# Temporal dynamic convolution and quantised 3x3 convolution: the first chunk's own tap in VectorE operations per frame, with new instruction orders

**Profile.** The page is one execution under the profiler, slowest core; times in us unless marked ns, Lnnn a source line. Parts: engine busy times, 40 slices in busy tenths (PEclk is TensorE's granted clock), DMA queues, the critical chain, the costliest instruction groups (busy, mean ns, idle before and its releaser), DMA issues.

```text
span 100.7 us, 1925 instructions
## 1 busy us (share of the span) xinstructions
PE 92.9 (92%) x600; PEld 82.8 (82%) x603; DVE 79.6 (79%) x228; ACT 59.0 (59%) x153; POOL 62.8 (62%) x81
## 2 busy tenths in 40 slices
PE   5997998998599999999999999999999999999960
PEld 1345776484298999999999999999999999999950
DVE  1489999999988999999779986899879899322220
ACT  0400297798969879978690899353627638182000
POOL 5217665297098978899789799779977870410000
PEclk9999999999999999999999999999999999999999
DMA  2999940000000000202220022002010412220122
GB/s 31 301 332 377 336 138 3 7 0 0 0 0 3 3 7 0 80 0 86 80 80 0 7 80 80 3 0 85 31 50 0 137 32 80 83 83 24 59 80 80
DMA packets 8785, 7.19 MB, mean 71 GB/s; under 512 B 431, under 2 KB 8644, under 8 KB 8772
## 3 DMA queue, kind: packets, MB, share of 16 engines
q1 hardware_dynamic: 8592, 6.91, 21.7%
q10 hardware_dynamic: 180, 0.11, 0.4%
HBM read 3.81 MB, written 3.21 MB: 70 GB/s over the span
## 4 chain that ended last, share of the span: by engine, by line
PE 67%; DVE 18%; DMA 5%; POOL 3%; ACT 2%; issue 1%; SPq 0%; DVEq 0%; POOLq 0%
PE conv_ps L358 50%; PE tap_ps L348 9%; DVE st L998 6%; PE front_ps L317 5%; DMA x_sb<-in_x_dram 5%; POOL x_sb L868 3%; PE turn_ps L330 2%; DVE w_lo L1146 2%; DVE g_sb L1046 1%; ACT u_int L616 1%; PE turn_ps L299 1%; DVE rc L1068 1%; DVE x_sb L1096 1%; DVE front_ps L1073 1%; DVE parts L1080 1%
## 5 line engine op out<-in xcount | busy, mean ns | idle before, releaser
L358 PE MATMUL conv_ps<-q,w_hi 128*128 128x364 f32 (+1 forms) x144 | 48.7, 338 | 0.2 <-ACT q L626 0.2
L358 PE MATMUL conv_ps<-q,w_lo 128*128 128x364 f32 (+1 forms) x144 | 48.5, 337 | 0.0
L868 POOL TENSOR_TENSOR x_sb<-x_sb,prod 128x784 f32<-128x784 f32 (+3 forms) x26 | 38.6, 1486 | 6.5 <-DVE prod L1096 4.4
L358 PEld LDWEIGHTS conv_ps<-q,w_hi 128*128 128x128 f32 x144 | 27.3, 189 | 0.2 <-ACT q L626 0.2
L358 PEld LDWEIGHTS conv_ps<-q,w_lo 128*128 128x128 f32 x144 | 27.3, 189 | 0.0
L820 POOL TENSOR_TENSOR rstd<-ve,neg_half 128x4 f32<-128x4 f32 (+1 forms) x13 | 15.1, 1161 | 16.2 <-DVE ve L1034 16.2
L1096 DVE TENSOR_TENSOR prod<-g_sb,tap_ps 128x784 f32<-128x784 f32 (+3 forms) x28 | 22.0, 786 | 0.5 <-ACT tap_ps L635 0.2
L616 ACT ACTIVATE u_int<-x_sb,sh,scl 128x196 int32<-128x196 f32 x32 | 16.2, 557 | 7.3 <-POOL sh L837 7.3
L998 DVE BATCH_NORM_STATS2 st<-x_sb 128x6 f32<-128x392 f32 x32 | 17.4, 566 | 2.1 <-DMA x_sb<-in_x_dram 1.9
L1117 DVE SCALAR_TENSOR_TENSOR x_sb<-conv_ps,bias_mean,x_sb 128x196 f32<-128x196 f32 x32 | 11.8, 409 | 8.3 <-PE conv_ps L358 8.3
L348 PE MATMUL tap_ps<-rows,sel 128*128 128x392 f32 (+1 forms) x64 | 17.7, 355 | 0.3 <-issue 0.3
(11 more groups left out here) (72 smaller groups left out, 77.9 us busy)
## 6 DMA issues: line engine op xcount, KB each, us to landing
x_sb<-in_x_dram SPq DMA_DIRECT2D x8, 392.0 KB, 6.7
out_dram<-x_sb SPq DMA_DIRECT2D x15, 196.0 KB, 2.5
wc_raw<-in_L_conv_weight_dram SPq DMA_DIRECT2D x1, 576.0 KB, 6.8
out_dram<-x_sb SPq DMA_DIRECT2D x1, 98.0 KB, 1.9
out_dram<-x_sb ACTq DMA_DIRECT2D x1, 98.0 KB, 2.1
wd_raw<-in_L_conv_W_weight_dram ACTq DMA_DIRECT2D x1, 10.0 KB
delta_row<-in_L_conv_delta_dram ACTq DMA_DIRECT2D x1, 0.0 KB
coded_row<-in_L_conv_coded_dram ACTq DMA_DIRECT2D x1, 0.0 KB
```

The lines of the kernel that those rows point to most:

```text
L358: return pe.matmul(o, weights[:, dy * KS + dx, :], q[:, pair, r0 + dy - 1:r1 + dy - 1, c0 + 2 * (dx - 1):c1 + 2 * (dx - 1)], **flags)
L868: pool.tensor_tensor(xs, xs, product_buffer(c, j)[:, f * PX:CW], ALU.add).then_inc(added, 1)
```

**Timings so far.**

| | before |
| --- | --- |
| measured times, median of 3 (lowest, highest) | 106.86 us (102.02, 109.68) |
| the profiled execution: its time, its span | 102.44 us, 100.7 us |
| granted clock of TensorE in it | 1.0 |
| TensorE busy (matmuls) | 92.9 us, 92% |
| VectorE busy | 79.6 us, 79% |
| ScalarE busy | 59.0 us, 59% |
| GpSimd busy | 62.8 us, 62% |
| share of the chain that ended last: TensorE, VectorE, DMA, GpSimd, ScalarE | 67, 18, 5, 3, 2% |

**Reference program.**

```python
def L0(x, W_weight):        # x is _gn(x); H = 4 heads, K = 5 taps, T = 8 frames of a clip
    w_logits = jnp.einsum('tbc,oc->tbo', xt, W_weight).reshape(T, B, H, K)
    weights = jax.nn.softmax(w_logits, axis=-1)
    xpad = jnp.pad(xt, ((4, 0), (0, 0), (0, 0)))
    windows = jnp.stack([xpad[k:k + T] for k in range(K)], axis=-1)
    return einsum('tbhrk,tbhk->tbhr', windows, weights)

def L1(x, weight, bias, delta, coded):   # x is _gn(x)
    q = jnp.clip(jnp.round(xg / 2**delta), -n, n - 1.0) * 2**delta   # per 16 channels
    return conv2d(q, weight, 3x3, padding 1) + bias

x = x + L0(_gn(x), L0_conv_W_weight)
x = x + L1(_gn(x), L1_conv_weight, ...)
```

**Modification.** For chunk 0 alone, `own_tap` is left out: ScalarE's four operations (one a frame) that add the deviation to the own tap in PSUM are gone. In `product`, the own tap of chunk 0 becomes four VectorE operations, one a frame, each of which computes (tap + deviation) x normalised frame. It waits for the spread tap and for the first deviation instead of ScalarE's semaphore; the other chunks wait for a count lower by one. Beside this the order of calls on TensorE, ScalarE, GpSimd and VectorE is another from the beginning to the end. The `keep_warm` matmuls are placed anew (together one fewer); no other operation is added or dropped. The diff below is cut to the start of each list; behind it the lists differ in the same manner, and the last run of convolution matmuls is 64 long instead of 66.

```diff
--- before.py
+++ after.py
@@ -398,161 +398,154 @@
...
             spread_tap(0, 0)
             spread_tap(0, 1)
-            keep_warm(3, conv_ps[1][:])
+            count_fitting()
+            keep_warm(4, conv_ps[1][:])
+            moments(0, 3)
+            pe.wait_ge(general_ready, 1)
+            is_general = pe.value_load(general[:], min_val=0, max_val=1)
+            keep_warm(2, conv_ps[1][:])
             spread_tap(0, 2)
-            count_fitting()
-            keep_warm(2, conv_ps[1][:])
-            token_logits(2, 0, 1)
+            spread_tap(0, 3)
+            keep_warm(5, conv_ps[1][:])
+            token_logits(2, 0, 2)
+            keep_warm(1, conv_ps[1][:])
             turn_probabilities(1)
-            token_logits(2, 1, 2)
-            spread_tap(0, 3)
-            keep_warm(1, conv_ps[1][:])
-            token_logits(2, 2, 3)
-            keep_warm(1, conv_ps[1][:])
-            token_logits(2, 3, 4)
-            keep_warm(2, conv_ps[1][:])
+            token_logits(2, 2, 4)
             spread_tap(1, 0)
             moments(0, 4)
             keep_warm(1, conv_ps[1][:])
             spread_tap(1, 1)
-            pe.wait_ge(general_ready, 1)
-            is_general = pe.value_load(general[:], min_val=0, max_val=1)
+            moments(1, 0)
+            keep_warm(6, conv_ps[1][:])
+            token_logits(3, 0, 4)
+            spread_tap(1, 2)
+            spread_tap(1, 3)
             keep_warm(1, conv_ps[1][:])
-            moments(1, 0)
-            keep_warm(4, conv_ps[1][:])
-            spread_tap(1, 2)
-            token_logits(3, 0, 1)
             turn_probabilities(2)
-            token_logits(3, 1, 2)
-            spread_tap(1, 3)
-            token_logits(3, 2, 4)
             keep_warm(1, conv_ps[1][:])
+            convolve(4)
             spread_tap(2, 0)
             spread_tap(2, 1)
-            keep_warm(1, conv_ps[1][:])
-            convolve(8)
+            convolve(7)
...
@@ -648,117 +641,116 @@
...
             high_weights(0)
+            high_weights(1)
             high_parts(0)
-            normalise(1, 0, 4)
-            high_weights(1)
+            normalise(1, 0, 3)
+            high_weights(2)
+            normalise(1, 3, 4)
+            take_rows(0)
             squared_means(0, 3)
-            take_rows(0)
-            high_weights(2)
+            normalise(2, 0, 1)
+            exponentials(1)
+            normalise(2, 1, 2)
             mean_and_bias(0)
-            exponentials(1)
-            normalise(2, 0, 1)
-            own_tap(0, 0, 3)
+            normalise(2, 2, 4)
             high_parts(1)
-            own_tap(0, 3, 4)
-            normalise(2, 1, 3)
+            normalise(3, 0, 2)
+            mean_and_bias(1)
             take_rows(1)
-            normalise(2, 3, 4)
-            normalise(3, 0, 2)
             squared_means(0, 4)
             normalise(3, 2, 4)
-            own_tap(1, 0, 1)
+            squared_means(1, 0)
             exponentials(2)
-            own_tap(1, 1, 2)
-            normalise(4, 0, 1)
-            squared_means(1, 0)
-            own_tap(1, 2, 3)
-            normalise(4, 1, 2)
+            own_tap(1, 0, 4)
             high_parts(2)
-            own_tap(1, 3, 4)
-            normalise(4, 2, 3)
-            take_rows(2)
+            normalise(4, 0, 3)
...
@@ -870,27 +862,27 @@
...
             inverse_deviation(0, 0)
             shift(0, 0)
-            fixed_zeros()
             step_power()
             limit_power()
             inverse_deviation(0, 1)
+            fixed_zeros()
             shift(0, 1)
             selection()
             inverse_deviation(0, 2)
             shift(0, 2)
-            inverse_deviation(0, 3)
+            pool.wait_ge(general_ready, 1)
+            is_general = pool.value_load(general[:], min_val=0, max_val=1)
             add_tap(0, 0)
             add_tap(0, 2)
             add_tap(0, 3)
+            inverse_deviation(0, 3)
             shift(0, 3)
-            pool.wait_ge(general_ready, 1)
-            is_general = pool.value_load(general[:], min_val=0, max_val=1)
...
@@ -1089,10 +1081,18 @@
                 dst = images(cols(x1_sb, c) if j == FIRST[half(c)] else product_buffer(c, j)[:])
                 i = HB * ORDER[c] - PAD_L + k
                 frames = images(g_sb[:])[:, i + f:i + HB, :]
-                if k < PAD_L:
+                if k < PAD_L or c == 0:
                     dve.wait_ge(tap_ready, tap_count(c, j))
                 else:
-                    dve.wait_ge(own_ready, c + 1)
+                    dve.wait_ge(own_ready, c)
+                if k == PAD_L and c == 0:
+
+                    dve.wait_ge(std_ready, 1)
+                    for n in range(HB):
+                        op = dve.scalar_tensor_tensor(dst[:, n, :], tap_buffer(c, j)[:, n, 0:PX], column(std, c, n),
+                                                      frames[:, n, :], ALU.add, ALU.mult)
+                    op.then_inc(prod_ready, 1)
+                    return
                 dve.tensor_tensor(dst[:, f:HB, :], frames, tap_buffer(c, j)[:, f:HB, 0:PX],
                                   ALU.mult).then_inc(prod_ready, 1)
 
@@ -1152,24 +1152,23 @@
             averaging_matrix()
             statistics(0, 0, 0)
             statistics(0, 0, 1)
+            tap_weights()
             squared_means(0, 0)
-            tap_weights()
             expanded_rows()
             statistics(0, 1, 0)
             negative_mean(0, 0)
             negative_square(0, 0)
+            statistics(0, 1, 1)
             deviation_squares(0, 0)
             variance(0, 0)
-            statistics(0, 1, 1)
             statistics(0, 2, 0)
             statistics(0, 2, 1)
             negative_mean(0, 1)
-            normalise(0, 0, 2)
             small_columns()
             negative_square(0, 1)
-            normalise(0, 2, 3)
+            deviation(0)
             deviation_squares(0, 1)
-            normalise(0, 3, 4)
+            normalise(0, 0, 4)
             statistics(0, 3, 0)
             statistics(0, 3, 1)
             taps_maximum(0)
@@ -1180,168 +1179,167 @@
             negative_mean(0, 2)
             sum_reciprocal(0)
             negative_square(0, 2)
-            deviation(0)
+            statistics(0, 4, 1)
             probabilities(0)
+            low_weights(0)
             deviation_squares(0, 2)
-            statistics(0, 4, 1)
             low_parts(0)
-            low_weights(0)
             variance(0, 2)
+            low_weights(1)
             statistics(0, 5, 0)
             statistics(0, 5, 1)
+            low_weights(2)
             quantisation_constants()
             taps_maximum(1)
-            low_weights(1)
+            product(0, 0)
+            general_flag()
             shifted_logits(1)
-            low_weights(2)
+            product(0, 1)
+            taps_sum(1)
             negative_mean(0, 3)
-            deviation(1)
-            taps_sum(1)
+            sum_reciprocal(1)
+            statistics(0, 6, 0)
+            probabilities(1)
+            product(0, 2)
             negative_square(0, 3)
-            sum_reciprocal(1)
+            low_parts(1)
             deviation_squares(0, 3)
-            product(0, 0)
-            probabilities(1)
+            statistics(0, 6, 1)
             variance(0, 3)
-            statistics(0, 6, 0)
-            general_flag()
-            low_parts(1)
-            product(0, 1)
-            statistics(0, 6, 1)
-            product(0, 2)
+            product(0, 3)
             statistics(0, 7, 0)
             statistics(0, 7, 1)
+            statistics(1, 0, 0)
             taps_maximum(2)
-            product(0, 3)
+            statistics(1, 0, 1)
+            negative_mean(0, 4)
             shifted_logits(2)
-            product(1, 0)
-            negative_mean(0, 4)
-            statistics(1, 0, 0)
             negative_square(0, 4)
-            statistics(1, 0, 1)
             deviation_squares(0, 4)
+            deviation(1)
+            variance(0, 4)
             taps_sum(2)
-            variance(0, 4)
             sum_reciprocal(2)
-            probabilities(2)
             negative_mean(1, 0)
             negative_square(1, 0)
             deviation_squares(1, 0)
+            probabilities(2)
             variance(1, 0)
             low_parts(2)
+            product(1, 0)
+            deviation(2)
             product(1, 1)
...
```

More of the change, by code:

```diff
@@ L400, in _ @@
             pe.wait_ge(warm_ready, 1)
-            keep_warm(8, first_bank)
+            keep_warm(7, first_bank)
             tap_weight_transpose()
+            keep_warm(2, first_bank)
+            moments(0, 0)
+            keep_warm(2, first_bank)
+            small_transposes()
             keep_warm(1, first_bank)
-            moments(0, 0)
-            keep_warm(3, first_bank)
[L406 to L409, removed]
@@ L410, in _ @@
-            token_logits(0, 0, 2)
-            keep_warm(1, first_bank)
[L412 to L418, removed]
+            moments(0, 1)
```

(257 more changed lines are left out.)

95 lines of the change are left out of this document (31 added, 64 removed).

**Estimate beforehand.** TensorE bounds the kernel from the first convolution on, VectorE ahead of it. Start 0.1 us earlier and spreads costing 0.5 us give a span about 0.4 us longer, 101.1 us; median 105.8 us, 80% range 101.8 to 108.6 us.

**Outcome.** Run time went up by 1.4%.

| | before | after |
| --- | --- | --- |
| median of all executions (lowest, highest) | 104.56 us of 4 (102.02, 109.68) | 103.75 us of 4 (103.13, 104.27) |
| ratio to before, 95% interval | | 1.0145 [1.0097, 1.0192] |
| the profiled execution: its time, its span | 102.44 us, 100.7 us | 103.13 us, 101.4 us |

The kernel became about 1.5% slower, 1.5 us: a small change, but its interval lies clear of 1. The medians seem to say the opposite because two of the four times of before (106.86 and 109.68 us) come from executions in which the chip ran disturbed; the ratio leaves such executions out. In a second comparison the changed kernel was at 1.0165 [1.0112, 1.0218] of before.

A forecast was written before the change was run, and what follows sets the result against it.

The forecast's parts named there:

- TensorE is full, therefore its work and its start set the end: From 30.78 us to about 97.3 us: almost unbroken TensorE work, so first convolution's start and TensorE work behind it set the end.
- The first convolution starts 0.1 us earlier: VectorE's queue ahead of the first convolution: a 0.76 us product moves behind, the new operation adds 0.67 us; start 0.1 us earlier.
- Two spreads move behind the first convolution and cost 0.5 us: TensorE, chunk 2: four matmuls, 1.00 us end to end, move behind the first convolution; half counted in a full pipe, 0.5 us.
- The hand-over from ScalarE is not worth much: Chunk 0's own-tap product: no wait for ScalarE, first addition about 1 us earlier, but VectorE's other work before the variance nearly unchanged.

**Why the prediction was wrong: a span sum without the moment at which chunk 6 is ready.**

The forecast was a span 0.4 us longer, "no change that can be seen", and the kernel measured 1.0145 [1.0097, 1.0192] of before, 1.5 us slower. The median of 103.75 us lay inside the stated 101.8 to 108.6 us, but that range was as wide as the scatter of the times of before and says little.

**The main cause.** TensorE runs dry for 0.86 us at 85 us, because chunk 6 of the second stage is quantised late. Before, its first half was ready at 84.50 us and TensorE took it at 84.70 us, 0.2 us later; after, TensorE had finished chunk 5 at 84.71 us and found the chunk ready only at 85.52 us. The work for it begins with the moments, a matmul that averages the chunk's statistics over its channel groups. The new order has these 28 convolution matmuls ahead of the chunk's first one (79.61 us), the old one 35 matmuls and two spreads ahead (77.83 us). With the moments placed five convolution matmuls earlier, and nothing else touched, the idle time was gone, and the changed kernel fell from 1.0165 (its ratio when measured again) to 1.0034 [0.9964, 1.0105] of before, which can't be told from no loss. With the order of the change but the operation as before the ratio was 1.0171 [1.0115, 1.0227]: the new VectorE operation has no part in it that could be measured.

**The delay of 1.02 us adds up from three rows.** The variance of chunk 6 ends at 80.68 us instead of 80.32 us (0.36 us): of the 1.8 us by which the moments stand later most is absorbed, as in the old order VectorE had two finishing operations and a product in the middle of this work. GpSimd then makes the scale (`scl`) and the shift (`sh`) of the quantisation, operations four columns wide. `scl` takes 0.77 us instead of 0.20 us (0.57 us), `sh` 0.93 us instead of 0.84 us (0.09 us). They are long because VectorE adds two tensors in SBUF at that time: in both traces the scale and the shift of every other chunk took 0.20 us, also where they ran during a VectorE product of the same size, 128x784 in 0.96 us, which has its taps in PSUM (before, at 54.17 and 54.45 us). Before (GpSimd and VectorE, then ScalarE's quantised half chunk and its first matmul):

```profile
80.40 1.02 POOL L820 TENSOR_TENSOR rstd<-ve,neg_half 128x4 f32<-128x4 f32 x1 [0.27 <-DVE ve L1034]
...
81.50 0.20 POOL L828 TENSOR_TENSOR scl<-rstd,rstep_row 128x4 f32<-128x4 f32 x1
81.58 0.97 DVE L1105 TENSOR_TENSOR prod<-prod,prod 128x784 f32<-128x784 f32 x1
81.78 0.84 POOL L837 TENSOR_TENSOR sh<-nm,scl 128x4 f32<-128x4 f32 x1
82.47 0.74 DVE L1117 SCALAR_TENSOR_TENSOR x_sb<-conv_ps,bias_mean,x_sb 128x196 f32<-128x196 f32 x2
...
84.00 0.50 ACT L626 CAST q<-u_int 128x392 fp32r<-128x392 int32 x1
...
84.70 0.34 PE L358 MATMUL conv_ps<-q,w_hi 128*128 128x392 f32 x1
```

After:

```profile
80.76 1.02 POOL L812 TENSOR_TENSOR rstd<-ve,neg_half 128x4 f32<-128x4 f32 x1 [0.97 <-DVE ve L1026]
...
81.60 0.97 DVE L1105 TENSOR_TENSOR prod<-prod,prod 128x784 f32<-128x784 f32 x1
81.86 0.77 POOL L820 TENSOR_TENSOR scl<-rstd,rstep_row 128x4 f32<-128x4 f32 x1
82.61 0.98 DVE L1109 TENSOR_TENSOR x_sb<-x_sb,prod 128x784 f32<-128x784 f32 x1
82.71 0.93 POOL L829 TENSOR_TENSOR sh<-nm,scl 128x4 f32<-128x4 f32 x1
...
85.02 0.50 ACT L619 CAST q<-u_int 128x392 fp32r<-128x392 int32 x1
...
85.57 0.45 PE L358 MATMUL conv_ps<-q,w_hi 128*128 128x392 f32 x1 [0.86 <-ACT q L619]
```

Before, `scl` started 0.08 us ahead of the first addition and only `sh` was caught; one of VectorE's finishing operations, which read PSUM, stood between the two additions. After, 0.36 us later, each of the two met an addition. Putting that one operation back between the additions brought `sh` to 0.20 us and the kernel from 1.0165 to 1.0050. The Trainium skill, SBUF — State Buffer, section "SBUF: two separate sides", has a rule for this: a VectorE operation with two SBUF inputs and a GpSimd operation that reads SBUF take a shared pair of ports as an exclusive lock, and whoever comes second waits for the whole instruction. The traces agree for GpSimd: `scl` and `sh` end 0.05 to 0.07 us behind the additions when they start during one, and beside the products and the finishing operation, which have one tensor in PSUM, they took 0.20 us. For the other direction they show nothing: the addition that started 0.08 us behind `scl` took the same 0.97 us as the others.

**TensorE is full, therefore its work and its start set the end.** This step failed. It took the unbroken chain of before for a guarantee and did not ask by how much each chunk is early. The answer stood in the trace: chunk 6 was ready only 0.2 us before TensorE took it, the smallest margin behind the first chunk (the next, for chunks 3 and 5, were 0.35 and 0.36 us). A new order that shifts four lists against each other needs that margin, chunk by chunk; the sum had no term for it.

**The first convolution starts 0.1 us earlier.** It started 0.99 us earlier, at 29.79 us. VectorE's busy time between the statistics of the second chunk and the variance that opens the second stage fell from 21.15 us (5.90 to 27.47 us) to 20.68 us (5.53 to 26.49 us), 0.47 us, where the forecast had 0.1 us. The new operation was mis-sized: four of its form took 1.39 us end to end, since each starts before the one ahead has ended, and not 4 x 409 ns = 1.64 us. So it costs 0.42 us more than the product it replaces, not 0.67 us. That is 0.25 us of the difference to the forecast; 0.1 us stays unassigned. Of the rest, 0.36 us is an earlier start, because VectorE had waited 0.3 us for the second chunk's input in the execution before, and 0.15 us is less idle time between. The 0.36 us hang on when the input came in one execution: in three other traces of this order the first convolution began at 29.8 to 30.2 us.

**Two spreads move behind the first convolution and cost 0.5 us.** Right in kind: in the pipe they took 0.66 us.

**The hand-over from ScalarE is not worth much.** The forecast had chunk 0's first addition start about 1 us earlier and none of it reach the first convolution. The addition started 1.93 us earlier (19.33 instead of 21.26 us). In the old order the step held: with the operation alone put in, the additions began 0.41 us later, and the variance that opens the second stage ended about 0.3 us later once a later input is taken off. In the new order it did not: with ScalarE's four operations put back VectorE waited 0.74 us for them, and the step took 2.76 us instead of 2.38 us. No difference showed in the time of the kernel.

Together, in the profiled pair: 0.99 us gained at the first convolution, 0.66 us given back by the spreads, 1.02 us by the late chunk (its first matmul came at 85.57 us, where the spacing of 0.17 us of the matmuls ahead would have put it at 84.55 us), 0.23 us by what I cannot assign; the last finishing operation begins 0.92 us later. Over all executions compared the loss is 1.5 us, against 0.7 us of span in this pair. Most of it goes with the stall (from 1.0165 to 1.0034), but other executions of the changed kernel had spans up to 102.8 us against 101.4 and 101.7 us in its two traces, and where they lose the further half microsecond or more was not seen in a trace. That stays open.

**What to carry to other kernels.**

When an engine looks full from end to end, note for every chunk how long its input lay ready before it was taken. The smallest of these margins, here 0.2 us, is what a new order of the other engines may use up before the full engine stops being the only term of the sum. A four-column operation on GpSimd in the chain to such a chunk belongs ahead of, or far from, VectorE operations that read two tensors in SBUF. An operation that replaces a hand-over is to be priced in the order it will stand in: up to the second stage the same four instructions cost about 0.3 us in the old order and saved 0.4 us in the new one, though for neither an effect on the time of the whole kernel was shown.

**What the runs showed of the hardware that I had not expected.**

A GpSimd operation of 128x4 (the scale or the shift of a chunk) takes 0.20 us ahead of such an addition or beside VectorE operations with one input in PSUM, and 0.77 to 1.04 us when it starts during, or together with, a VectorE addition of 128x784 with both inputs in SBUF (0.97 us); its end follows the end of the addition by 0.05 to 0.07 us. The convolution matmuls beside the same additions kept their 0.33 to 0.35 us. Four VectorE operations of 128x196 with one input in PSUM, 400 ns each in the profile, take 1.39 us together, 0.33 us from start to start.
